# A macaron block on one core: shifted values copied by VectorE, gate columns interleaved, context matmuls in fours

## The chip, the core and the metric

The kernel runs on one core of a Trainium2 chip. The metric is the device time of one execution in microseconds (us). Three executions of the kernel before took 1535.06, 1535.08 and 1535.86 us, median 1535.08.

## The reference

The input x is 16 batches of 512 positions with 256 features, in fp32. Each batch passes through a half-weighted mixture-of-experts layer, a windowed attention, and the same mixture of experts again:

```python
x = x + 0.5 * ffn(layernorm(x))
x = x + attn(layernorm(x))
x = x + 0.5 * ffn(layernorm(x))
# ffn, E = 8 experts, K = 2 chosen, hidden size h = 128
shared = silu(X @ sW1 + sb1) @ sW2 + sb2
logits = X @ routing_W.T + expert_bias
activation = sqrt(softplus(logits))
top_vals, top_idx = top_k(activation, 2)
combine = sum(one_hot(top_idx) * top_vals)            # one weight per position and expert, 6 of 8 zero
y[e] = silu(X @ rW1[e] + rb1[e]) @ rW2[e] + rb2[e]
ffn = shared + sum_e combine[:, e] * y[e]
# attn, 16 heads of 16, window of 64 positions up to and with the query's own
scores = q . k_window / 4, masked before position 0
ctx = softmax(scores) @ v_window ;  attn = ctx @ Wo
```

## The kernel before

**Numbers.** Most matmuls are made three times: an operand is split into a high part (fp32r) and the rest, and `three` (L1081) multiplies high by high, low by high and high by low. ScalarE makes the high part, VectorE or GpSimd the low part.

**Stages of a batch.** A step has a name and a batch. The first expert layer has the prefix p, the second q. On TensorE `X` transposes the normed input, `L` makes the logits, `C` transposes the gate columns, `H0` to `H8` are the first matmuls of the shared and the eight routed experts (6 matmuls of 512 columns each), and `Y0` to `Y8` the second (12 of 256 columns each, all into the accumulator `yb`). At `Y4` four more matmuls add the second biases, by `cft` (the transposed gates) and `b2s`. The attention has `aX` (transposes), `Q00` to `Q11` (queries and keys), `V0` and `V1` (values), and for 16 groups j, which are 2 halves of the heads by 8 windows of 64 queries: `S` (scores, 4 matmuls), `P` (4 transposes of the probabilities) and `U` (context). `O0` and `O1` are the output projection.

**Around them.** VectorE's `mx` subtracts the maximum, adding the mask, ScalarE's `ex` is the exponential, `ri` and GpSimd's `pn` normalise, `P` transposes into the one PSUM buffer `ptb`, and ScalarE's `ph` copies that into one of four buffers `pt` (NPT = 4). `S` writes the one buffer `sb_`, so that S of the next group waits for the whole `mx` of this one. `cth` and `ctl` read the context `cxb`, of which there is also only one.

**U.** The context of one group is 8 matmuls of 32 by 64 in four column strips of the array, one head of a pair after the other. The trace has two records for each. A `U` step makes UG = 2 groups: U1, U3, ... U15 are 8 steps for each batch.

**Shifted values.** A window reaches over two blocks of 128 positions. `va` holds the values by blocks, `vb` the same values shifted by 64 positions. The step `VS` on the queue of SyncE (L598 to L607) fills `vb` from `va` with two DMAs. The U steps from the third group of a half on wait for it (L1171).

**Gates.** VectorE's `R2` (L986 to L1002) puts the eight combine weights of each position into `cfs[128, 4, 128]`, in columns 0 to 7, 32 to 39 (rounded), 40 to 47 (the rest) and 48 to 55, with ones in 56 and 57. `C` transposes each of the four tiles of positions, so a PSUM bank of 128 by 512 results. ScalarE's `cr` copies 8 rows of it to `cfrow`, SyncE's `pG1` or `qG1` writes them to memory and `sp0` to `sp7` read each back, broadcast to 128 partitions, as `gate`. `ct` copies the whole bank to `cft`. In the very first and very last expert layer (`by_pe`) the broadcast is made by TensorE instead: `B0` to `B7`, one matmul of 512 columns each (L1220), copied out by ScalarE's `K`.

**Order.** The instructions of each engine stand in lists written out by hand. HEAD is the start, ORDER the loop, in which the number after the dash is the distance in batches, and TAIL the end, with the batch after the equals sign. About three stages of neighbouring batches are interleaved on TensorE: the attention of one, the first layer of the next, the second layer of the one before. `Z`n and `Zg`n are fillers: n transposes of the identity, two records each, that nothing reads. They stand in HEAD and TAIL alone: Z 112 and Zg 61.

```python
for w in range(j % NW - UG + 1, j % NW + 1):                 # U, L1175
    for hd in range(2):
        for r in range(NP):
            mm = nc.tensor.matmul(cxb[32 * r:32 * r + 32, w, :], v[:, hd, blk, ...], pt[:, k, ...], ...)
```

Of the kernel before, what the change touches and what calls it, by code (L numbers as in the profile page):

```python
# [29 lines left out]
pgh3-4 ex5-5 pgh4-4 ph3-5 qxh0-6 ex6-5 pt6-4 qxh1-6 pgh5-4 ph4-5 pgh6-4 ex7-5 ph5-5 qen-6 pt7-4 pt8-4 ex8-5  # L30
pgh7-4 qt0-6 ph6-5 pgh8-4 qcr-6 ex9-5 qct-6 qgh0-6 pN2-3 qt1-6 ph7-5 qt2-6 ex10-5 cth0-5 pxh0-3 qgh1-6
qgh2-6 pxh1-3 ex11-5 qt3-6 aN2-4 qt4-6 ph8-5 qgh3-6 axh0-4 ph9-5 axh1-4 pen-3 qgh4-6 ex12-5 qh00-4 qh01-4
ph10-5 ex13-5 qt5-6 qt6-6 qgh5-6 qgh6-6 qh10-4 qh11-4 ph11-5 qt7-6 ex14-5 ph12-5 qgh7-6 ex15-5 ph13-5 vh0-4
qt8-6 pt0-3 ph14-5 pcr-3 pct-3 qgh8-6 pgh0-3 ph15-5 ex0-4
# [1251 lines left out]
```

## Time and profile before

| | |
|---|---|
| median of three runs | 1535.08 us |
| span of the profiled execution | 1534.7 us |
| TensorE matmuls busy | 1500.8 us (98%), 13997 records |
| VectorE busy | 1159.2 us (76%) |
| ScalarE busy | 1132.0 us (74%) |
| GpSimd busy | 802.3 us (52%) |
| granted TensorE clock, mean of the span | 0.998 |

Matmuls overlap in the array, so a record is longer than the time until the next one starts. How fast TensorE works is read from starts: the distance from one start to the next. Busy shares tell only that something was in the array.

### The profile page before, as it was taken

How to read it: one execution, taken by the hardware profiler on the slowest of the kernel's cores; microseconds unless marked ns; L12 is line 12 of the kernel's file. 1: busy time of each engine (PE TensorE's matmuls, PEld its weight loads, DVE VectorE, ACT ScalarE, POOL GpSimd, SP SyncE). 2: the span in 40 equal slices, each digit the busy share in tenths (PEclk: the TensorE clock that was granted, in tenths of full speed). 3: DMA queues.
4: the chain of work that ended last, by engine and by line, in shares of the span. 5: the costliest groups of instructions: out<-in, count | busy, mean ns of one | idle time of the engine just before them, and what ended most of it. 6: DMA issues, size and time to landing. Idle time of an engine off the chain costs nothing.

```text
span 1534.7 us, 41465 instructions
## 1 busy us (share of the span) xinstructions
PE 1500.8 (98%) x13997; PEld 1355.1 (88%) x13997; DVE 1159.2 (76%) x4773; ACT 1132.0 (74%) x3416; POOL 802.3 (52%) x794
## 2 busy tenths in 40 slices
...
GB/s 120 32 190 148 151 112 192 84 180 132 98 173 106 193 98 149 144 105 185 92 182 117 131 133 122 188 84 180 130 98 174 109 187 82 141 120 129 128 57 28
DMA packets 264408, 199.66 MB, mean 130 GB/s; under 512 B 150875, under 2 KB 220934, under 8 KB 264198
## 3 DMA queue, kind: packets, MB, share of 16 engines
...
q8 instruction: 112, 1.84, 0.5%
q14 instruction: 98, 0.80, 0.2%
...
## 4 chain that ended last, share of the span: by engine, by line
PE 62%; DVE 14%; SPq 6%; issue 6%; DMA 4%; ACT 4%; POOL 4%; DVEq 0%; POOLq 0%; ACTq 0%
PE gb L1083 8%; PE gb L1085 8%; PE gb L1084 8%; PE yb L1083 6%; PE yb L1085 6%; PE yb L1084 6%; PE ptb L1161 5%; PE sb_ L1152 4%; SPq L594 3%; PE cxb L1180 3%; DMA gate<-gates_pair 2%; POOL gl L687 2%; DVE pr L949 2%; SPq L589 2%; PE gb L1202 2%
## 5 line engine op out<-in xcount | busy, mean ns | idle before, releaser
L687 POOL TENSOR_TENSOR gl<-ag,gh 128x512 fp32r<-128x512 f32 x288 | 387.4, 1350 | 309.8 <-ACT gh L790 305.9
L743 ACT ACTIVATE pr<-pr,mx 128x128 f32<-128x128 f32 x1024 | 397.2, 392 | 37.9 <-DVE mx L949 34.3
L670 POOL TENSOR_TENSOR pr<-pr,rinv 128x512 f32<-128x512 f32 x256 | 277.9, 1092 | 230.5 <-DVE rinv L957 229.1
L1083 PE MATMUL yb<-w2h,gh 128*128 128x256 f32 x1152 | 334.1, 290 | 3.3 <-POOL gl L687 2.8
L1084 PE MATMUL yb<-w2h,gl 128*128 128x256 f32 x1152 | 321.5, 279 | 0.0
L1085 PE MATMUL yb<-w2l,gh 128*128 128x256 f32 x1152 | 321.5, 279 | 0.0
L949 DVE CUSTOM_DVE_ANT_0 pr<-sb_,mask 128x128 f32<-128x128 f32 x1024 | 236.1, 286 | 71.8 <-PE ptb L1161 47.4
L805 ACT ACTIVATE tt<-gb,b1half 128x512 f32<-128x512 f32 x288 | 195.8, 681 | 117.3 <-PE gb L1085 101.2
L1083 PE MATMUL gb<-xh,w1h 128*128 128x512 f32 x576 | 241.4, 419 | 2.7 <-DVE ag L1021 2.5
L790 ACT ACTIVATE gh<-ag 128x512 fp32r<-128x512 f32 x288 | 178.8, 627 | 85.4 <-DVE ag L1027 51.7
L1021 DVE SCALAR_TENSOR_TENSOR ag<-gb,b,gate 128x512 f32<-128x512 f32 x256 | 188.7, 745 | 66.7 <-ACT tt L805 34.5
L1027 DVE SCALAR_TENSOR_TENSOR ag<-tt,ag 128x512 f32<-128x512 f32 x288 | 229.1, 803 | 3.6
L1085 PE MATMUL gb<-xl,w1h 128*128 128x512 f32 x576 | 227.7, 395 | 0.0
L1084 PE MATMUL gb<-xh,w1l 128*128 128x512 f32 x576 | 226.7, 394 | 0.0
L1083 PEld LDWEIGHTS yb<-w2h,gh 128*128 128x128 f32 x1152 | 216.4, 188 | 11.0 <-POOL gl L687 7.1
L1084 PEld LDWEIGHTS yb<-w2h,gl 128*128 128x128 f32 x1152 | 216.6, 188 | 2.5
L1085 PEld LDWEIGHTS yb<-w2l,gh 128*128 128x128 f32 x1152 | 216.1, 188 | 0.0
L743 ACT ACTIVATION_READ_ACCUMULATOR pr<-pr,mx 128x1 f32 x1024 | 194.8, 190 | 0.0
L749 ACT ACTIVATE pt<-ptb 128x512 f32<-128x512 f32 x256 | 149.9, 586 | 45.8 <-PE ptb L1161 45.4
L1152 PE MATMUL sb_<-ks,qs 128*128 128x128 f32 x1024 | 153.9, 273 | 9.4 <-DVE mx L949 7.4
L1161 PE MATMUL ptb<-ident,pr 128*128 128x128 f32 x1024 | 158.4, 277 | 1.5 <-POOL pr L670 0.9
L1152 PEld LDWEIGHTS sb_<-ks,qs 128*128 128x128 f32 x1024 | 137.1, 190 | 21.4 <-DVE mx L949 11.9
...
## 6 DMA issues: line engine op xcount, KB each, us to landing
...
ks<-qk_dram SPq DMA_DIRECT2D x256, 128.0 KB, 2.9
qs<-qk_dram SPq DMA_DIRECT2D x512, 64.0 KB, 2.5
...
vb<-va SPq DMA_DIRECT2D x32, 384.0 KB, 7.5
...
```

Of the source, the lines that this page charges most:

```text
L670: nc.gpsimd.tensor_tensor(pr[:, k], pr[:, k], rinv[:, k, :].unsqueeze(2).to_broadcast([P, NP, P]), ALU.mult).then_inc(a_pn, 1)
L687: nc.gpsimd.tensor_tensor(gl[:, k, :], ag[:, k, :], gh[:, k, :].bitcast(F32), ALU.subtract).then_inc(f_gl, 1)
L743: nc.scalar.activation(pr[:, k, r, :], pr[:, k, r, :], ACT.Exp, bias=mx[:, k, r:r + 1], scale=-1.0, accum_out=rsum[:, k, r:r + 1]).then_in ...
L805: nc.scalar.activation(tt[:, g % NTT, :], bank("%sH%d" % (s[0], e), b), ACT.Tanh, bias=b1half[:, e:e + 1], scale=0.5).then_inc(f_t, 1)
L949: nc.vector.tensor_tensor_reduce(out=pr[:, k, r, :], in0=sb_[:, r, :], in1=mask[:, min(j % NW, 1), :], scale=-SCALE, scalar=3e38, op0=ALU. ...
L1021: nc.vector.scalar_tensor_tensor(ag[:, k, :], hbk, b1[:, e:e + 1], gate[:, m, :], ALU.add, ALU.mult).then_inc(f_a, 1)
L1027: nc.vector.scalar_tensor_tensor(ag[:, k, :], tt[:, g % NTT, :], 1.0, ag[:, k, :], ALU.add, ALU.mult).then_inc(f_g, 1)
L1083: nc.tensor.matmul(dst, ah, bh, start=start, stop=False, **kw)
L1084: nc.tensor.matmul(dst, al, bh, start=False, stop=False, **kw)
L1085: return nc.tensor.matmul(dst, ah, bl, start=False, stop=stop, **kw)
L1152: mm = nc.tensor.matmul(sb_[:, r, :], qs[:, w // 4, r, w % 4].rearrange("p h q -> p (h q)"), ks[:, r, k0:k0 + P], start=True, stop=True)
L1161: mm = nc.tensor.transpose(ptb[:, r * P:(r + 1) * P], pr[:, k, r, :], ident[:])
```

## The change

- `VS` goes from SyncE to VectorE: two copies of 64 partitions by 768 values, from `va` to `vb`. The two DMAs fall away. The two heads' layout is unchanged but for some padding.
- `cfs` becomes `[128, 32, 4]` in memory: column c of tile t lies at 4c + t. The four groups of eight weights and the two ones take 26 of 32 columns, and all four tiles of positions stand in 128 columns. `C` is one transpose. `cft` is 128 by 128. `cr` copies 32 rows of 128, and one DMA writes them.
- `b2s` has a copy for each tile with the other tiles' rows zero, so the bias matmuls stay four of 256 columns. `B` becomes four matmuls of 128 columns with a selecting matrix for each tile.
- UG becomes 4: U3, U7, U11, U15, four steps for each batch instead of eight.
- All lists are new. Fillers are now Z 77 and Zg 38. At the end of the last layer Z30 has become Z4. `qT` of VectorE, which reads `yb` for the result, comes after `R2` of the last layer and no longer before `R1`.

```diff
 ORDER (TensorE, the loop)
-qY8-7 S1-5 U15-6 V1-5 pY0-4 S2-5 O0-6 P0-5 S3-5 pH1-4 P1-5 S4-5 pH2-4 O1-6 S5-5 pH3-4 U1-5 pH4-4 pY1-4 P2-5
-pH5-4 pH6-4 pY2-4 S6-5 P3-5 qX0-6 pY3-4 S7-5 qX1-6 pY4-4 U3-5 P4-5 qL-6 P5-5 pY5-4 S8-5 pH7-4 pY6-4 pH8-4
-U5-5 qH0-6 S9-5 P6-5 qC-6 S10-5 pY7-4 pY8-4 qH1-6 P7-5 qH2-6 pX0-3 U7-5 P8-5 qY0-6 S11-5 pX1-3 qH3-6 S12-5
...
+pH1-4 P0-5 S3-5 O0-6 pH2-4 P1-5 S4-5 pH3-4 O1-6 pY0-4 pH4-4 S5-5 pY1-4 P2-5 pH5-4 P3-5 pY2-4 S6-5 pH6-4 qX0-6
+pY3-4 qX1-6 S7-5 pY4-4 P4-5 qL-6 U3-5 pH7-4 pH8-4 pY5-4 P5-5 S8-5 qH0-6 pY6-4 S9-5 qC-6 P6-5 qH1-6 pY7-4 pY8-4
+P7-5 S10-5 pX0-3 qH2-6 S11-5 qY0-6 P8-5 U7-5 qH3-6 pX1-3 P9-5 qH4-6 S12-5 pL-3 qY1-6 aX0-4 S13-5 aX1-4 qY2-6
...
 ORDER (ScalarE)
+aN2-4 ex11-5 qgh3-6 ph9-5 cth0-5 axh0-4 axh1-4 pen-3 ph10-5 ex12-5 qh00-4 qh01-4 qgh4-6 qt5-6 ex13-5 ph11-5
...
 ORDER (VectorE)
-qT-7 ri0-5 mx1-5 ctl1-6 ri1-5 vl1-5 mx2-5 aR0-6 mx3-5 ri2-5 mx4-5 ri3-5 pa1-4 pg1-4 aR1-6 pa2-4 qN1-6 pg2-4
...
+mx2-5 ctl1-6 ri1-5 vl1-5 mx3-5 aR0-6 pa1-4 VS-5 pg1-4 ri2-5 mx4-5 pa2-4 pg2-4 ri3-5 aR1-6 pa3-4 qN1-6 pg3-4
...
 ORDER (SyncE)
-qsp4-7 qsp5-7 qsp6-7 qsp7-7 QW0-5 ST00-5 ST01-5 pG1-4 OUT-7 QW1-5 psp0-4 psp1-4 psp2-4 psp3-4 VS-5 ST10-5
+ST01-5 psp0-4 psp1-4 psp2-4 psp3-4 QW1-5 psp4-4 psp5-4 psp6-4 ST10-5 psp7-4 ST11-5 qG1-6 OUT-7 qsp0-6 qsp1-6
...
 TAIL (TensorE, its last lines)
-qY6=14 qX0=15 qX1=15 Zg1=14 qY7=14 qL=15 qY8=14 qH0=15 Z30=15 qY0=15 qC=15 qH1=15 qH2=15 qB0=15 qH3=15
-qB1=15 qB2=15 qH4=15 qB3=15 qH5=15 qB4=15 qB5=15 qY1=15 qH6=15 qY2=15 qB6=15 qB7=15 Zg1=15 qH7=15 qY3=15
+qY4=14 qH7=14 qH8=14 qY5=14 qX0=15 qX1=15 qY6=14 qL=15 qH0=15 qY7=14 qH1=15 qY8=14 qH2=15 Z4=15 qC=15 qB0=15
+qB1=15 qY0=15 qH3=15 qB2=15 qH4=15 qH5=15 qB3=15 qB4=15 qY1=15 qB5=15 qY2=15 qH6=15 qY3=15 qB6=15 qB7=15 qH7=15
...
-    CR = P
+    CR = 32
...
-        YB2, UG = 4, 2
+        YB2, UG = 4, 4
...
-        b2s = sb("b2s", [P, D], F32R)
+        b2s = sb("b2s", [P, NT, D], F32R)
...
-        cfrow = xn_flat[0:E, 2 * NT * E * E:]
+        cfrow = xn_flat[0:E * NT, 2 * NT * E * E:2 * NT * E * E + P]
...
-        cfs = sb("cfs", [P, NT, CR])
-        cft = sb("cft", [P, L], F32R)
+        cfs_ = sb("cfs", [P, CR, NT])
+        cfs = cfs_.rearrange("p c t -> p t c")
+        cft = sb("cft", [P, P], F32R)
...
+        def both(t, first):
+            return t.rearrange("p (h x) -> p h x", h=2)[:, :, first * D:(first + NBLK - 1) * D] \
+                .rearrange("p h (y i d) -> p h y i d", i=2, d=DH)[:, :, :, 0, :]
...
-                    sp.dma_start(gates[n % 2], cfrow).then_inc(f_g1, 16)
+                    sp.dma_start(gates[n % 2].rearrange("e (t l) -> (e t) l", t=NT), cfrow).then_inc(f_g1, 16)
...
-                    sp.wait_ge(a_vl, 2 * b + 2)
-                    wait(sp, a_pv, NJ * b - 1)
-                    sp.dma_start(vb[0:64, :, :, :].rearrange("p h b d -> p h (b d)"),
-                                 va[64:128, :, 0:NBLK - 1, :].rearrange("p h b d -> p h (b d)")) \
-                        .then_inc(a_vs, 16)
...
-                    nc.scalar.activation(cft[:], bank(s[0] + "C", b), ACT.Copy).then_inc(f_cth, 1)
+                    nc.scalar.activation(cft[:], bank(s[0] + "C", b)[:, 0:P], ACT.Copy).then_inc(f_cth, 1)
...
-                    nc.vector.tensor_copy(cfs[:, :, 32:32 + E].bitcast(F32R), cfs[:, :, 0:E]).then_inc(f_cf, 1)
-                    nc.vector.tensor_copy(cfs[:, :, 48:48 + E].bitcast(F32R), cfs[:, :, 0:E]).then_inc(f_cf, 1)
+                    nc.vector.tensor_copy(cfs[:, :, 2 * E:3 * E], cfs[:, :, 0:E]).then_inc(f_cf, 1)
+                    nc.vector.tensor_copy(cf2[:].bitcast(F32R), cfs[:, :, 0:E]).then_inc(f_cf, 1)
...
+                elif s == "VS":
+                    dve.wait_ge(a_vl, 2 * b + 2)
+                    wait(dve, a_pv, NJ * b - 1)
+                    nc.vector.tensor_copy(both(vb_, 0)[0:64], both(va_, 0)[64:P]).then_inc(a_vs, 1)
+                    nc.vector.tensor_copy(both(vb_, 0)[64:P], both(va_, 1)[0:64]).then_inc(a_vs, 1)
...
-                    for t in range(NT):
-                        mm = nc.tensor.transpose(tile[:, t * P:(t + 1) * P], cfs[:, t, :], ident[:])
-                    mm.then_inc(f_ct, 1)
+                    nc.tensor.transpose(tile[:, 0:P], cfs_[:, :, :].rearrange("p c t -> p (c t)"), ident[:]).then_inc(f_ct, 1)
...
-                    nc.tensor.matmul(spread_to(m), sel[:, m:m + 1].to_broadcast([P, P]), cft[:], start=True, stop=True) \
-                        .then_inc(f_gpe, 1)
+                    for t in range(NT):
+                        mm = nc.tensor.matmul(spread_to(m)[:, t * P:(t + 1) * P], sel[:, t, m:m + 1].to_broadcast([P, P]), cft[:],
+                                              start=True, stop=True)
+                    mm.then_inc(f_gpe, 1)
...
                         for t in range(NT):
-                            mm = nc.tensor.matmul(yb[:, t, :], cft[:, t * P:(t + 1) * P], b2s[:],
+                            mm = nc.tensor.matmul(yb[:, t, :], cft[:], b2s[:, t, :],
```

## Rows read from the trace of the kernel before

**Rows 1.** The stretch of ten whole batches: busy us (instructions) by engine.
```profile
297.60:1208.40 910.80, 901.84 (x8542) 816.10 (x8541) 710.70 (x2974) 695.76 (x2125) 494.79 (x480) 1.00 0.49 137
```
**Rows 2.** Waits of TensorE in that stretch: total us, times, longest.
```profile
PEld sb_ L1152 <- DVE mx L949: 8.9, 12, 1.0
...
PE yb L1083 <- POOL gl L687: 1.2, 5, 0.5
```
**Rows 3.** Groups of TensorE: gate transposes and both fillers; count | busy, mean ns.
```profile
L1096 PE MATMUL cxb<-ident 128*128 128x128 f32 x224 | 29.4, 291 | 5.2 <-POOL sel L627 5.2
...
L1210 PE MATMUL gb<-ident,cfs 128*128 128x128 f32 x128 | 19.6, 276 | 0.8 <-DVE cfs L1001 0.8
...
L1092 PE MATMUL gb<-ident 128*128 128x128 f32 x122 | 18.1, 281 | 0.0
```
**Rows 4.** Timeline of TensorE at one C step: start us, us, instruction.
```profile
778.97 0.60 PE L1210 MATMUL gb<-ident,cfs 128*128 128x128 f32 x4
779.32 0.36 PE L1083 MATMUL yb<-w2h,gh 128*128 128x256 f32 x1
779.52 0.28 PE L1084 MATMUL yb<-w2h,gl 128*128 128x256 f32 x1
779.64 0.28 PE L1085 MATMUL yb<-w2l,gh 128*128 128x256 f32 x1
```
**Rows 5.** Timeline of TensorE at one U step of two groups.
```profile
707.24 0.40 PE L1085 MATMUL gb<-xl,w1h 128*128 128x512 f32 x1
707.57 0.65 PE L1180 MATMUL cxb<-pt,va 128*32 128x64 f32 x32
708.15 0.50 PE L1083 MATMUL gb<-xh,w1h 128*128 128x512 f32 x1
708.49 0.40 PE L1084 MATMUL gb<-xh,w1l 128*128 128x512 f32 x1
```
**Rows 6.** Timeline of TensorE where two U steps stand side by side.
```profile
1422.40 0.43 PE L1180 MATMUL cxb<-pt,vb 128*32 128x64 f32 x16
...
1423.43 0.66 PE L1161 MATMUL ptb<-ident,pr 128*128 128x128 f32 x4
```
**Rows 7.** Timeline of TensorE at two B steps of the first layer.
```profile
27.51 0.40 PE L1220 MATMUL sb_<-cft,selr 128*128 128x512 f32 x1
27.75 0.39 PE L1220 MATMUL ptb<-cft,selr 128*128 128x512 f32 x1
```
**Rows 8.** Timeline of TensorE in the last layer: end of L, filler Z30, C.
```profile
1492.51 0.25 PE L1202 MATMUL gb<-rw,xl 128*128 128x8 f32 x1
...
1495.53 6.86 PE L1096 MATMUL cxb<-ident 128*128 128x128 f32 x60
...
1504.12 0.60 PE L1210 MATMUL gb<-ident,cfs 128*128 128x128 f32 x4
```
**Rows 9.** Timeline of VectorE and GpSimd there: the routing chain between L and C.
```profile
1496.03 1.29 DVE L1044 SCALAR_TENSOR_TENSOR axn<-yb,xres 128x512 f32<-128x512 f32 x2
1497.24 0.16 DVE L891 TENSOR_SCALAR zw<-en 128x8 f32<-128x8 f32 x1
...
1501.29 1.26 POOL L687 TENSOR_TENSOR gl<-ag,gh 128x512 fp32r<-128x512 f32 x1 [0.54 <-ACT gh L790]
1501.34 1.25 DVE L998 CAST cfs<-cfs 128x32 fp32r<-128x32 f32 x1
1502.50 0.17 DVE L999 CAST cfs<-cfs 128x32 fp32r<-128x32 f32 x1
...
1502.71 0.19 DVE L1001 TENSOR_TENSOR cfs<-cfs 128x32 f32<-128x32 f32 x1
```
**Rows 10.** Groups of VectorE: copies of 256 columns, from PSUM and within SBUF.
```profile
L933 DVE COPY va<-gb 128x256 f32<-128x256 f32 x32 | 13.5, 423 | 14.1 <-ACT va L737 13.0
...
L825 DVE CAST b2s<-pr 128x256 fp32r<-128x256 f32 x1 | 0.3, 322 | 0.0
```
**Rows 11.** DMA issues of SyncE for the shifted values: count, KB each, us to landing.
```profile
vb<-va SPq DMA_DIRECT2D x32, 384.0 KB, 7.5
```
**Rows 12.** Groups of ScalarE: the copy behind P and one of those behind C.
```profile
L749 ACT ACTIVATE pt<-ptb 128x512 f32<-128x512 f32 x256 | 149.9, 586 | 45.8 <-PE ptb L1161 45.4
...
L785 ACT ACTIVATE cft<-gb 128x512 fp32r<-128x512 f32 x32 | 18.3, 573 | 5.4 <-PE gb L1210 5.4
```

More of the change, by code:

```diff
@@ L30 @@
[L30 to L34, printed above, removed]
+ex1-5 pgh0-4 ph0-5 pt1-4 ex2-5 pt2-4 ex3-5 pt3-4 ph1-5 pgh1-4 ex4-5 pgh2-4 ph2-5 pgh3-4 pt4-4 pt5-4 qN2-6 pgh4-4
@@ L78 @@
-ex14=0 ph12=0 pt2=2 qh10=1 ex15=0 qh11=1 ph13=0 pgh2=2 vh0=1 ph14=0 pt3=2 pt4=2 ph15=0 pgh3=2 pgh4=2 cth1=0
-ex0=1 vh1=1 ex1=1 pt5=2 ex2=1 ph0=1 pt6=2 pgh5=2 ph1=1 qN2=0 pgh6=2 ex3=1 pt7=2 pt8=2 qxh0=0 ex4=1 ph2=1
-qxh1=0 pgh7=2 ex5=1 ph3=1 pgh8=2 ex6=1 ph4=1 qen=0 ex7=1 qt0=0 ph5=1 ex8=1 ph6=1 ph7=1 qcr=0 qct=0 cth0=1
-ex9=1 qgh0=0 pN2=3 qt1=0 ph8=1 aN2=2 qt2=0 pxh0=3 qgh1=0 ex10=1 qt3=0 pxh1=3 ph9=1 qgh2=0 qt4=0 ex11=1
-ex12=1 axh0=2 axh1=2 qgh3=0 qgh4=0 ph10=1 pen=3 ex13=1 qt5=0 ph11=1 qh00=2 qh01=2 ph12=1 qt6=0 ph13=1 qgh5=0
@@ new lines @@
+pgh4=1 ex1=0 pgh5=1 ex2=0 pt7=1 ph0=0 ex3=0 pgh6=1 ph1=0 pxh0=2 pt8=1 ex4=0 pxh1=2 pgh7=1 ph2=0 ex5=0 ph3=0
+pen=2 ex6=0 pgh8=1 ph4=0 ph5=0 pt0=2 ex7=0 ph6=0 ex8=0 aN2=1 pcr=2 ph7=0 axh0=1 pct=2 axh1=1 ex9=0 pgh0=2 cth0=0
+ex10=0 ph8=0 qh00=1 qh01=1 ex11=0 ph9=0 pt1=2 pt2=2 ex12=0 ph10=0 ex13=0 ph11=0 pgh1=2 qh10=1 pt3=2 ex14=0
+ph12=0 pgh2=2 qh11=1 pgh3=2 ph13=0 ex15=0 pt4=2 pt5=2 vh0=1 ph14=0 pgh4=2 ph15=0 ex0=1 cth1=0 vh1=1 ex1=1 pgh5=2
+ex2=1 pt6=2 ph0=1 pt7=2 ph1=1 qN2=0 ex3=1 qxh0=0 pgh6=2 qxh1=0 ph2=1 pt8=2 ex4=1 ph3=1 pgh7=2 ex5=1 ex6=1 ph4=1
@@ L176 @@
[L176 to L180 removed]
+ex1=11 pt1=12 vh1=11 cth1=10 pt2=12 ex2=11 ph0=11 ex3=11 pgh1=12 ph1=11 pt3=12 ex4=11 ph2=11 qN2=10 pgh2=12
@@ new lines @@
+pt4=12 qxh0=10 ex5=11 qxh1=10 ph3=11 pgh3=12 pt5=12 ex6=11 pgh4=12 qen=10 ph4=11 pt6=12 pgh5=12 pgh6=12 pt7=12
+ph5=11 ex7=11 pt8=12 ex8=11 qcr=10 qct=10 ph6=11 qt0=10 pgh7=12 ph7=11 pgh8=12 ex9=11 pN2=13 qt1=10 qgh0=10
+ex10=11 cth0=11 qt2=10 qgh1=10 qt3=10 ph8=11 qgh2=10 pxh0=13 aN2=12 qt4=10 ph9=11 axh0=12 pxh1=13 axh1=12
+ex11=11 ph10=11 ex12=11 qgh3=10 pen=13 qh00=12 ex13=11 qgh4=10 qt5=10 qh01=12 ph11=11 ex14=11 qgh5=10 qt6=10
+qt7=10 pcr=13 ph12=11 pct=13 ph13=11 vh0=12 qgh6=10 ex15=11 qgh7=10 qt8=10 pt0=13 qh10=12 ph14=11 qgh8=10
@@ new lines @@
+ph15=11 vh1=12 cth1=11 qh11=12 ex0=12 pt1=13 ex1=12 pgh0=13 pgh1=13 ph0=12 pt2=13 ex2=12 ex3=12 ph1=12 pt3=13
+ex4=12 pgh2=13 pt4=13 ph2=12 qN2=11 pgh3=13 qxh0=11 ph3=12 pgh4=13 pt5=13 pt6=13 qxh1=11 ex5=12 ex6=12 ph4=12
+pgh5=13 qen=11 pt7=13 ex7=12 pt8=13 pgh6=13 ph5=12 ph6=12 ex8=12 qcr=11 ph7=12 ex9=12 pgh7=13 qt0=11 cth0=12
+pgh8=13 ex10=12 qt1=11 ph8=12 qgh0=11 pN2=14 qt2=11 qct=11 ex11=12 pxh0=14 qgh1=11 ph9=12 qt3=11 aN2=13 pxh1=14
+qgh2=11 axh0=13 axh1=13 qgh3=11 qt4=11 ph10=12 qh00=13 qh01=13 ex12=12 qt5=11 ph11=12 ex13=12 qgh4=11 qgh5=11
```

418 lines of the change are left out of this document (202 added, 216 removed).

## The prediction

> **What bounds the kernel now.** I read the windows first: in the stretch of ten whole batches (910.8 us, so 91.1 us for each) TensorE has something in it for 901.8 us, VectorE for 710.7, ScalarE for 695.8, GpSimd for 494.8 [rows 1]. The clock column says 1.00, so no time is lost to a lower clock there. A busy share near 99% could still hide slow issue, so the second view is TensorE's waits in the same stretch. The longest one is `S` behind `mx`, 8.9 us in 12 times, and `Y` behind `gl` adds 1.2 us [rows 2]. Some 10 us of 911 are waits for others. The third view is the timeline of TensorE, start to start: matmul follows matmul at 0.12 us for 256 columns and 0.23 to 0.24 us for 512 [rows 4, 5, 7]. So in the middle of the kernel TensorE's own list is the time. What leaves that list is gained, as long as the others, who have 200 us of 911 free, still come in time. At the end it is different: there a chain through VectorE sets the time, and TensorE runs a filler of 6.86 us [rows 8].
>
> **Gate transposes.** 128 transposes become 32 [rows 3]. A block of four runs from 778.97 to 779.32, and the next matmul still takes 0.20 us until its successor starts, where 0.12 is usual [rows 4]: 0.35 + 0.08 = 0.43, so 0.109 us for each. 96 fewer are 10.5 us, all on TensorE's path. ScalarE's copy of the result, 0.57 us 32 times [rows 12], reads 128 instead of 512 columns, and the one of the gate rows likewise. Both are off the path and come out shorter by some 0.3 us each. I cost them at nothing, since ScalarE has spare time in the middle, and in the first and last layer they are two of many links. The gate DMA writes the same bytes in 32 rows instead of 8. It is hidden, as the gates come a stage before they are needed.
>
> **Context in fours.** This is the largest term. One step of two groups runs from 707.57 to 708.15, 0.58 us [rows 5]. Two such steps side by side take 1422.40 to 1423.43, 1.03 us [rows 6], so 2 x 0.58 - 1.03 = 0.13 us is the stop between them. Beyond that, each step is entered 0.33 us after the start of the last wide matmul instead of 0.23, and the first wide matmul behind it takes 0.34 instead of 0.23 [rows 5]. Going in and out costs 0.10 + 0.11 us more. One step fewer is worth 0.23 us (entry and stop alone) to 0.34 us. I take 0.31, nearer the upper end, since only what follows the step can shrink that last part. 128 steps become 64, and three pairs already stand side by side, so 61 x 0.31 = 18.9 us, with bounds 14.0 and 20.7.
>
> **Bias and broadcast.** The four bias matmuls keep count and width: nothing. `B` goes from 16 matmuls of 512 columns at 0.24 us [rows 7] to 64 of 128 columns. Fillers of that width follow each other at 6.86 / 60 = 0.114 us [rows 8]. 16 x (4 x 0.114 - 0.24) = +3.5 us, in the first and last layer. If they fall into waits there the cost is 0; I take all of it.
>
> **The end.** From the last `L` matmul (1492.51) to `C` (1504.12) are 11.6 us, with three steps of 1.4 us of useful work in them (Y8, H0, Y0) and the filler [rows 8], so 7.4 us are lost. The chain on VectorE contains `qT`, which holds it for 1.2 us (1496.03 to 1497.24), and ends at 1502.9 [rows 9]. The change puts `qT` behind the chain and five useful steps before `C` (H0, Y7, H1, Y8, H2, 7.0 us). `C` can then come 9.3 us after `L` instead of 11.6, and 2.3 us are lost. The gain is 7.4 - 2.3 = 5.1 us. Without a shorter chain it is 3.9. If the later steps wait for `B` and its copies after all, it is near 0.
>
> **Other fillers.** Besides Z30 to Z4 (26) there are 32 fewer fillers, two records each at 0.114 us: 7.3 us. A filler stands where a wait is expected, and taking it away gains only if the wait goes too. Bounds are 0 and 7.3; I take half, 3.6.
>
> **Shifted values.** The DMAs took 7.5 us to land [rows 11], and no row shows a U step that waited for them, so their going gains nothing on TensorE; it frees SyncE's queue before the keys' `ST10`. The two copies are new on VectorE. Copies of 256 columns take 0.32 us within SBUF and 0.42 us from PSUM [rows 10]; 32 columns take 0.17 [rows 9]. For 768 values that gives 0.6 to 1.3 us, so 1.2 to 2.6 us for each batch. Behind them in VectorE's list stand `pg1`, `ri2` and `mx4`, and for these wait `gh1`, `pn2` and, through `mx4`, `S5`. TensorE has O1, pY0 and two H steps, 5.6 us, between `S4` and `S5`, and that is the cover. Without it the whole price is 16 x 2.6 = 42 us. I take 0, because VectorE's free time is 20 us for each batch [rows 1].
>
> **The shared port.** At 1501.34 a copy of 32 columns took 1.25 us, beside GpSimd's `gl`, which ran from 1501.29 for 1.26 us. The next copy, with GpSimd idle, took 0.17 us [rows 9]. So such a copy can stand until GpSimd's operation ends, at a price of 1.1 us. The Trainium skill says this too (SBUF — State Buffer, "Who interferes with whom"): copies of VectorE can take a second port that belongs to GpSimd too, and whoever comes second waits for the other's whole operation. By that rule, the trace agrees, each copy of `VS` could also hold GpSimd back, and this speaks against moving the shift to VectorE.
>
> **Sum.** The profiled execution has a span of 1534.7 us, 0.4 below the median. 1534.7 - 10.5 - 18.9 - 5.1 - 3.6 + 3.5 = 1500.1, and with the 0.4 it is **1500.5 us**. In the middle this is a batch of 91.1 - 6 x 0.109 - 4 x 0.31 = 89.2 us.
>
> **Rivals.**
> *A merged context step makes ScalarE wait.* There are four `pt` buffers, and a step of four groups holds them all until it begins. `ph4` has to wait for the end of U3, directly behind P4, where now it waits for U1; `ph8`, `ph12` and the next `ph0` likewise. ScalarE works in order: behind `ph8` stand `qt3` and `pxh1`, behind `ph4` `pt7` and `pt8`, and for these TensorE waits. The single `ptb` also ties the next `P` to it. For it speaks that in the new list P8 stands directly before U7, 1.0 us long [rows 6], and the copy adds 0.59 us [rows 12]. Against it: 1.8 us of H3 and X1 follow before P9. If the 1.0 + 0.59 = 1.6 us reach TensorE once in each batch, 16 x 1.6 = 26 us of the gain are lost, and 13 if half of it does: 1508 to 1527 us, with 1514 as the middle.
>
> *The order gives back more.* The waits of `S` for `mx` go (9 us of the middle, some 14 over all), and all the filler time: 1500.5 - 7 - 4 = 1490, range 1484 to 1494.
>
> *The gain is taken by another chain.* If VectorE, with new work, cannot go below the present 91.1 us for each batch, the 1.9 us of each batch come back as waits of `S` for `mx`, and the fillers' time as waits too: 1500.5 + 16 x 1.9 + 3.6 = 1534.5, no difference. VectorE's 71.1 us of 91.1 speak against it.
>
> *Slower: VectorE's copies are held by GpSimd and hold `mx`.* Each copy at 1.3 us plus 1.1 us beside `gl` or `pn`, two for each batch: 4.8 us x 16 = 77 us, if the 5.6 us of cover are already used up by aR0, pa1 and pg1. Then 1500.5 + 77 = 1577. It turns the sign when more than 34.6 / 16 = 2.2 us of each batch is uncovered. With 3 us uncovered it is 1548. For it speaks the 1.25 us row; against it that GpSimd is busy only 54% of the time [rows 1], that the copy is probably nearer 0.6 us, and that the gap between two `S` is wide.
>
> *The change doesn't do what it says:* a step of four could still stop at every second group, because of the switch between `va` and `vb`. The two steps side by side contain that switch and do not stop [rows 6]. I fold this into the lower bound of 14.0 us: 1505.
>
> **How the numbers follow.** The sum holds, 1494 to 1508: 0.60. The order gives more, 1484 to 1494: 0.10. ScalarE waits at the merged steps, 1508 to 1530: 0.20. Another chain takes all, within 0.2% (1532 to 1538): 0.04. VectorE held, slower: 0.06. About 0.2%, 3 us, is what a measurement of this kernel can tell from no change. Faster by over 0.2% is 0.60 + 0.10 + 0.20 = 0.90. The range from 1489 to 1520 takes the first case, the nearer half of the second and most of the third, some 0.80.
>
> **What would show it.** C: 32 transposes in the group instead of 128. U: 64 steps, each about 1.03 us to the next start, and a batch of 89.2 us in the middle. The end: Z of 8 records instead of 60 and `C` some 9.3 us behind the last `L`. Shift: a copy line of 32 instructions with a mean of 0.6 to 1.3 us; a mean over 1.5 us would show the port. The prediction is wrong if TensorE's waits in the middle grow from 10 us to more than 20, seen as `S` behind `mx`, or as `P` or `H` behind ScalarE's `pt` copy.

## The result, and the profile after

The changed kernel takes 1578.6 us (median of four, 1572.4 to 1587.1) against 1535.1 for the kernel before. A fourth execution of the kernel before took 1640.4 us and is left out as a slow run. The ratio is 1.029, 95% interval 1.025 to 1.033. Forecast were 1500.5 us, range 1489 to 1520: the sign was wrong. The profiled execution took 1572.4 us, with a span of 1570.7. This is its page, first the span, then the line of busy times:

```profile
span 1570.7 us, 41167 instructions
...
PE 1497.5 (95%) x13833; PEld 1356.1 (86%) x13833; DVE 1269.7 (81%) x4813; ACT 1112.5 (71%) x3416; POOL 826.5 (53%) x791
```

VectorE is the surprise: 1269.7 us where it had 1159.2, 110 us more. The new copies account for 19. Below is the row of windows that answers to [rows 1]; it ends 2 us short of ten whole batches:

```profile
298.60:1235.60 937.00, 903.13 (x8423) 818.11 (x8423) 785.89 (x2971) 682.24 (x2117) 508.85 (x479) 0.99 0.45 125
```

Counted as in [rows 1], from one `aX1` (298.61) to the tenth behind it (1237.57), a batch takes 93.9 us where it took 91.1. TensorE was without work for 9 us of that stretch, now for 34. VectorE has gone from 710.7 to 785.9 us. The waits of TensorE in that stretch, which answer to [rows 2]:

```profile
PE gb L1206 <- DVE cfs L994: 18.8, 9, 2.2
PE sb_ L1149 <- DVE mx L942: 8.4, 10, 0.9
```

The first row is new: `C`, the transpose of the gate columns, waits 2.2 us once in nearly every batch for the end of VectorE's routing chain (`cfs`). Over the whole run the group has 30.3 us. First, though, what was to come off did come off. The groups of TensorE that answer to [rows 3], and one merged context step on the timeline, to be laid beside [rows 5]:

```profile
L1093 PE MATMUL cxb<-ident 128*128 128x128 f32 x154 | 20.9, 298 | 0.0
...
L1089 PE MATMUL gb<-ident 128*128 128x128 f32 x76 | 10.3, 279 | 0.0
L1206 PE MATMUL gb<-ident,cfs 128*128 128x128 f32 x32 | 10.1, 314 | 32.1 <-DVE cfs L994 30.3 <-DVE ag L1013 1.8
```
```profile
453.95 0.65 PE L1177 MATMUL cxb<-pt,va 128*32 128x64 f32 x32
454.42 0.41 PE L1177 MATMUL cxb<-pt,vb 128*32 128x64 f32 x16
454.64 0.41 PE L1177 MATMUL cxb<-pt,va 128*32 128x64 f32 x16
454.98 0.50 PE L1080 MATMUL gb<-xh,w1h 128*128 128x512 f32 x1
```

There are 32 transposes, 116 filler records fewer, and a step of four groups takes 1.03 us to the next start. By the prediction's terms, with all 116 fillers at 0.114 us (13 us), TensorE's own list has become 10.5 + 18.9 + 13 - 3.5 = some 39 us shorter, an estimate. The span is 36 us longer. So some 75 us have been added: waits between the instructions, and instructions at the lower clock.

**Where the 75 us are.** I counted TensorE's start-to-start distances against the usual one of each pair. Gaps at full clock went from 29 us to 81; 35 us of them stand before `C`, 17 before `S`. The excess in stretches of the lower clock went from 3 us to 22. That makes 71 of 75. Two rows of windows show such a stretch (columns: TensorE, its weight load, VectorE, ScalarE, GpSimd, then granted clock, DMA share, GB/s):

```profile
744.00:747.40 3.40, 0.66 (x4) 0.52 (x4) 2.65 (x13) 3.15 (x11) 3.32 (x5) 1.00 0.00 0
...
748.70:752.10 3.40, 3.40 (x13) 2.83 (x11) 2.89 (x14) 2.05 (x4) 2.34 (x2) 0.52 0.70 205
```

TensorE has almost nothing to do until 747.69, as `S` waited 0.89 us and `C` 2.22. Then it is busy without a gap, yet has 13 instructions in 3.4 us at a granted clock of 0.52, half speed, 1.2 GHz. Before, two such stretches summed to 6.8 us; now there are twelve with 47.8 us, and the six from 277.5 to 1032 us begin in or right behind a wait of `C`. Not every wait brings one: those that ended at 466.9, 654.7 and 842.5 us were as long, and no such stretch followed.

**Why `C` waits.** The timeline of VectorE and GpSimd between the end of `L` (453.77) and `C` (466.95), one batch:

```profile
455.00 0.42 DVE L871 TENSOR_TENSOR xn<-lg 128x256 f32<-128x256 f32 x1
455.45 1.41 DVE L872 TENSOR_TENSOR xn<-lg 128x256 f32<-128x256 f32 x1
456.89 1.40 DVE L873 TENSOR_TENSOR xn<-xn,before 128x256 f32<-128x256 f32 x1
458.32 1.15 DVE L874 TENSOR_TENSOR xn<-xn 128x256 f32<-128x256 f32 x1
...
464.68 1.27 DVE L985 SCALAR_TENSOR_TENSOR cfs<-rank,sq 128x32 f32<-128x32 f32 x1 [0.67 <-POOL sq L666]
465.85 0.23 DVE L985 SCALAR_TENSOR_TENSOR cf<-rank,sq 128x32 f32<-128x32 f32 x1
```
```profile
455.18 2.83 POOL L672 TENSOR_TENSOR gl<-ag,gh 128x512 fp32r<-128x512 f32 x2 [1.60 <-ACT gh L775]
457.96 1.23 POOL L655 TENSOR_TENSOR pr<-pr,rinv 128x512 f32<-128x512 f32 x1
462.50 2.14 POOL L666 TENSOR_TENSOR sq<-lp,phalf 128x8 f32<-128x8 f32 x1 [3.31 <-DVE lp L890]
464.62 1.26 POOL L672 TENSOR_TENSOR gl<-ag,gh 128x512 fp32r<-128x512 f32 x1
```

The three rank comparisons from 455.45 are equal in size to the one ahead of them, which took 0.42. Each now takes as long as the GpSimd operation beside it: `gl`, `gl`, `pn`. Behind the power (`sq`) the 32-column operation that forms `cfs` is held by the next `gl`, 1.27 us where the following one takes 0.23. That is 1.0 + 1.0 + 0.7 + 1.0 = 3.7 us in one chain. Before, GpSimd's last `gl` ended ahead of the comparisons, and its next operation was the power, from 456.90. The same batch in the kernel before:

```profile
451.28 1.28 POOL L687 TENSOR_TENSOR gl<-ag,gh 128x512 fp32r<-128x512 f32 x1 [0.44 <-ACT gh L790]
453.17 0.43 DVE L881 TENSOR_TENSOR xn<-lg 128x256 f32<-128x256 f32 x1
453.63 0.43 DVE L882 TENSOR_TENSOR xn<-xn,before 128x256 f32<-128x256 f32 x1
454.10 0.43 DVE L883 TENSOR_TENSOR xn<-xn 128x256 f32<-128x256 f32 x1
...
459.75 0.18 DVE L992 SCALAR_TENSOR_TENSOR cfs<-rank,sq 128x32 f32<-128x32 f32 x1
```

The chain ended 9.3 us behind the start of the last `L` matmul and now ends 13.1 us behind it. The rest of the chain changed too, but nearly cancels: an `ag` of 0.7 us now stands in it and the power takes 0.5 us longer, while VectorE no longer lets the finished power lie for 1.2 us. TensorE's work beside the chain has stayed the same, five wide steps and the small ones: from the last `L` to `C` 9.7 us before, without a wait, and 13.2 now with the waits in it. VectorE's groups show it over all 32 passes (mean ns; before, the same three comparisons had 493, 426 and 456, and the operation of L985 had 214):

```profile
L873 DVE TENSOR_TENSOR xn<-xn,before 128x256 f32<-128x256 f32 x32 | 32.1, 1004 | 1.1
L872 DVE TENSOR_TENSOR xn<-lg 128x256 f32<-128x256 f32 x32 | 27.5, 859 | 1.1
L874 DVE TENSOR_TENSOR xn<-xn 128x256 f32<-128x256 f32 x32 | 23.0, 719 | 1.1
L985 DVE SCALAR_TENSOR_TENSOR cfs<-rank,sq 128x32 f32<-128x32 f32 x32 | 21.6, 674 | 6.4 <-POOL sq L666 6.3
...
L1042 DVE COPY vb<-va 64x768 f32<-64x768 f32 x16 | 10.1, 632 | 0.5
L1043 DVE COPY vb<-va 64x768 f32<-64x768 f32 x16 | 8.9, 557 | 0.5
```

The Trainium skill has the rule in the section from which the prediction took only its part on copies (SBUF — State Buffer, "Who interferes with whom"): a VectorE instruction with two inputs in SBUF contends with a GpSimd instruction that reads SBUF, one with at most one SBUF input outside the fast modes doesn't. The rows agree. `ag<-gb,b,gate`, with one input in PSUM, has a mean of 745 ns before and 743 after.

### The profile page after: what moved, and what is told of

Read it like the earlier page. It is cut to its first block, busy times and chain, and to the rows that moved or that the text cites. A ratio compares the mean times of both kernels' runs of the same rounds, so it can differ in the third digit from the quotient of the medians.

```text
span 1570.7 us, 41167 instructions
## 1 busy us (share of the span) xinstructions
PE 1497.5 (95%) x13833; PEld 1356.1 (86%) x13833; DVE 1269.7 (81%) x4813; ACT 1112.5 (71%) x3416; POOL 826.5 (53%) x791
## 4 chain that ended last, share of the span: by engine, by line
PE 53%; DVE 22%; issue 12%; POOL 9%; ACT 4%; DMA 0%; ACTq 0%; DVEq 0%; POOLq 0%
PE gb L1080 9%; PE gb L1082 8%; PE gb L1081 8%; PE yb L1080 5%; PE yb L1081 5%; PE yb L1082 5%; PE ptb L1158 4%; PE sb_ L1149 4%; POOL pr L655 3%; POOL gl L672 3%; DVE ag L1019 3%; PE cxb L1177 2%; DVE ag L1013 2%; DVE pr L942 2%; POOL sq L666 2%
## 5 line engine op out<-in xcount | busy, mean ns | idle before, releaser
L655 POOL TENSOR_TENSOR pr<-pr,rinv 128x512 f32<-128x512 f32 x256 | 289.9, 1134 | 292.9 <-DVE rinv L950 292.7
L1080 PE MATMUL yb<-w2h,gh 128*128 128x256 f32 x1152 | 340.5, 296 | 3.1 <-POOL gl L672 2.9
L1081 PE MATMUL yb<-w2h,gl 128*128 128x256 f32 x1152 | 327.9, 285 | 0.0
L1082 PE MATMUL yb<-w2l,gh 128*128 128x256 f32 x1152 | 327.1, 284 | 0.0
L1019 DVE SCALAR_TENSOR_TENSOR ag<-tt,ag 128x512 f32<-128x512 f32 x288 | 261.2, 909 | 3.9
L1081 PE MATMUL gb<-xh,w1l 128*128 128x512 f32 x576 | 230.9, 401 | 0.0
L1080 PEld LDWEIGHTS yb<-w2h,gh 128*128 128x128 f32 x1152 | 221.1, 192 | 9.8 <-POOL gl L672 5.3
L1081 PEld LDWEIGHTS yb<-w2h,gl 128*128 128x128 f32 x1152 | 221.3, 192 | 3.0
L1082 PEld LDWEIGHTS yb<-w2l,gh 128*128 128x128 f32 x1152 | 220.4, 191 | 0.0
L1149 PE MATMUL sb_<-ks,qs 128*128 128x128 f32 x1024 | 157.6, 277 | 13.3 <-DVE mx L942 12.9
L1149 PEld LDWEIGHTS sb_<-ks,qs 128*128 128x128 f32 x1024 | 138.7, 192 | 24.5 <-DVE mx L942 18.4
```

Source lines behind the costliest of these rows:

```text
L655: nc.gpsimd.tensor_tensor(pr[:, k], pr[:, k], rinv[:, k, :].unsqueeze(2).to_broadcast([P, NP, P]), ALU.mult).then_inc(a_pn, 1)
L1019: nc.vector.scalar_tensor_tensor(ag[:, k, :], tt[:, g % NTT, :], 1.0, ag[:, k, :], ALU.add, ALU.mult).then_inc(f_g, 1)
L1080: nc.tensor.matmul(dst, ah, bh, start=start, stop=False, **kw)
L1081: nc.tensor.matmul(dst, al, bh, start=False, stop=False, **kw)
L1082: return nc.tensor.matmul(dst, ah, bl, start=False, stop=stop, **kw)
L1149: mm = nc.tensor.matmul(sb_[:, r, :], qs[:, w // 4, r, w % 4].rearrange("p h q -> p (h q)"), ks[:, r, k0:k0 + P], start=True, stop=True)
```

## The experiments

**Theory 1:** the new orders lay GpSimd's `gl` and `pn` beside the routing chain, VectorE's operations with two SBUF inputs are held there, and `C` waits. **Theory 2:** the new orders are out of step for another reason. **Theory 3:** the copies of the shifted values do it. In the diffs below, which are abridged, `-` and `+` show what the run changed against the kernel named.

**e1: the changed kernel with short GpSimd operations.**
```diff
- tensor_tensor(pr[:, k], pr[:, k], rinv ..., ALU.mult)
+ tensor_tensor(pr[:, k, :, 0:16], pr[:, k, :, 0:16], rinv ..., ALU.mult)
- tensor_tensor(gl[:, k, :], ag[:, k, :], gh[:, k, :] ..., ALU.subtract)
+ tensor_tensor(gl[:, k, 0:64], ag[:, k, 0:64], gh[:, k, 0:64] ..., ALU.subtract)
```


> The changed kernel with GpSimd's two big operations cut short: the low part gl covers 64 of 512 columns and the normalisation pn 16 of 128 columns of each head (the rest is left out, so the numbers computed are not the reference's). Theory 1, the shared port: the routing chain between L and C is long only because GpSimd's operations hold VectorE's two-input operations. Then L882 to L884 of the chain (the rank operations) fall back to 0.43 us, C follows the last L by some 10 us instead of 13.2, TensorE's 35 us of waits for C and most of the 49 us at the lower clock go: 1490 to 1505 us. Theory 2, the new lists: the chain stands at a bad place on VectorE whatever GpSimd does. Then the wait for C stays near 2.4 us for each batch and the time stays above 1550. Theory 3, the copies of the shifted values: no large change either, above 1550.

The other columns of `gl` and `pr` are not computed, so GpSimd does less work here. 1490.2 us (ratio 0.971, 0.970 to 0.973), a batch of 88.7 us. TensorE's waits for `C` and one comparison of VectorE:
```profile
PE gb L1208 <- DVE cfs L996: 0.7, 2, 0.6
```
```profile
L875 DVE TENSOR_TENSOR xn<-xn,before 128x256 f32<-128x256 f32 x32 | 13.6, 425 | 1.1
```
That is 88 us below the changed kernel. But shorter GpSimd operations also shorten every chain in which they are a link. So it needs its counterpart:

**e2: the kernel before with the same edit.**

> The control: the kernel before with the same two GpSimd operations cut short (64 of 512 and 16 of 128 columns, the rest left out). It measures what shorter GpSimd operations give a kernel whose chain met none of them. All theories: its middle is bound by TensorE's own list, so 1525 to 1535 us, with L to C unchanged at 9.7 us. If it falls by more than 20 us, the first run does not speak of the port alone.

1521.2 us (0.992, 0.990 to 0.994), 4 us below the range expected. The same relief is worth 14 us in the old order and 88 in the new one. And with GpSimd mostly out of the way the change itself is worth 1521.2 - 1490.2 = 31 us, of 34.6 forecast. In sum the terms were nearly right for a kernel with GpSimd's operations cut short.

**e3: `C` later in the new order,** behind `pY7`, and its copies behind `pgh8`, in the loop and batches 10 to 13.
```diff
- S9-5 qC-6 P6-5 qH1-6 pY7-4 pY8-4
+ S9-5 P6-5 qH1-6 pY7-4 qC-6 pY8-4
```


> The changed kernel with C of the second layer moved behind Y7 in TensorE's list (2.2 to 3.3 us later) in the loop and for batches 10 to 13, and ScalarE's copies of it (cr, ct) behind gh8. GpSimd and VectorE are as they were, so the collisions stay. Theory 1 and 2: the wait of 2.4 us at C goes, since 2.4 is less than 3.3, and the lower clock behind it with it: 1530 to 1550 us, unless the later gates become late for their experts. Theory 3, the copies themselves: no change, 1572 or more.

1616.1 us (1.054, 1.051 to 1.057): missed. `C` has only 6.3 us of waits left, but the gates come later and TensorE waits elsewhere, also 16.3 us for ScalarE's `pt` and 13.0 for `gl`:
```profile
PE gb L1079 <- DVE ag L1012: 24.6, 12, 2.8
PE sb_ L1148 <- DVE mx L941: 15.1, 18, 1.4
```
So the wait at `C` isn't a slot in the wrong place; the chain that it ends has no slack behind it either.

**e4, e5, e9: parts of the change in the old orders.** e5 has the interleaved gate columns alone (`CR = 32`, one transpose, `B` in four; UG = 2, shifted values by DMA), e9 the context in fours alone, e4 both.
```diff
- YB2, UG = 4, 2
+ YB2, UG = 4, 4      # e9, e4; U1, U5, U9, U13 leave TensorE's list, U11 of b = 13, 15 goes ahead of P13
```


> The lists of the kernel before, the shift left to SyncE and context steps of two; only the interleaved gates (one transpose, one transfer, B of 4 x 128 columns). It tells whether the gates or the merged steps made e4 slow. By the prediction's terms 1535.5 - 10.5 + 3.5 = 1528.5 us. If the slowness of e4 (1564) comes from the merged context steps, 1522 to 1535 here; if any shift of TensorE against GpSimd in hand-written lists brings waits, above 1540.

1557.8 us (1.014, 1.012 to 1.016): above 1540, with context steps of two.

> One part alone without the new lists: the lists of the kernel before, the shift left to SyncE's DMAs, but one gate transpose and context steps of four (U1, U5, U9, U13 are taken out of the list, U11 of batches 13 and 15 moved ahead of P13). By the terms of the prediction: 1535.5 - 10.5 (C) - 18.9 (U) + 3.5 (B) = 1509.6 us, range 1503 to 1518. If ScalarE waits at the merged steps (the rival of the prediction), 1520 to 1535. If these parts themselves were what made the changed kernel slow, above 1550.

1563.9 us (1.020, 1.017 to 1.022): missed by 54 us.

> The kernel before with one part of the change alone: context steps of four groups, in the old orders (every U1, U5, U9 and U13 of TensorE's list taken out, U11 of batches 13 and 15 ahead of P13); gate columns and shifted values as they were. If the part's price can be had in the old orders, its 18.9 us of issue come off: 1515 to 1522. If the old orders hold the engines in step so tightly that any moved step brings waits (as the run of gates alone at 1557.8 and that of gates and fours at 1563.9 suggest), the gain is eaten: 1532 to 1545, with TensorE waiting for VectorE's mx and ag and ScalarE's pt.

1542.5 us (1.003, 1.001 to 1.005), where 18.9 us of issue had been taken out. Its waits:
```profile
PE sb_ L1148 <- DVE mx L945: 12.7, 23, 1.1
...
PE gb L1206 <- DVE cfs L997: 5.1, 14, 1.5
PE yb L1079 <- POOL gl L683: 4.7, 19, 0.5
PE ptb L1157 <- ACT pt L745: 2.9, 9, 0.7
```
In the kernel before these were 7.4 us (12 times), 0.8, 2.8 and 0.6. The saved time turns into many small waits, and a batch takes 90.8 instead of 91.1 us, where 4 x 0.31 = 1.2 less were forecast. `C` shows how: a `U` step fewer between `L` and `C` makes TensorE arrive sooner, while the routing chain still takes its 9.3 us, so TensorE waits 0.3 us for it in each batch. In the old order `C` starts only 0.4 us behind the end of its chain, and of the 16 `S` of a batch two stand 0.1 and 0.2 us behind the end of their `mx` and one waits for it. So neither part brought its price in the old orders, and this was missing from the prediction. Why the gates alone cost 22 us (e5) isn't settled: VectorE's waits for the gate DMA went from 12.0 to 24.5 us and the stretches of the lower clock from 6.8 us to 20.5, but what comes first I did not separate.

**e6: e4 with e1's short GpSimd operations.**

> The kernel of e4 (old lists, gates, context steps of four) with GpSimd's two big operations cut short as in e1 (64 of 512 and 16 of 128 columns, the rest left out). Theory 1, GpSimd beside VectorE: the waits that e4 got are again ones behind GpSimd, so it falls by more than the 14 us by which the kernel before fell in e2, to 1490 to 1505 us. Theory 2, ScalarE waiting at the merged steps: e4's 29 us stay, so 1535 to 1550.

1556.6 us (1.014, 1.013 to 1.016), 7 us below e4 and outside both ranges. In the old order the holds by GpSimd are not the reason, as theory 1 would have had it for e4. The 88 us of e1 belong to the new orders.

**e7: the changed kernel, `gl` and `pn` each as two halves.**
```diff
- gl[:, k, :] = ag[:, k, :] - gh[:, k, :]
+ for c in (0, 256): gl[:, k, c:c+256] = ag[:, k, c:c+256] - gh[:, k, c:c+256]
```


> The changed kernel with each of GpSimd's two big operations made as two of half the columns (all of it is computed). The port is then held for some 0.7 us at a time instead of 1.3. Theory 1: a two-input operation of VectorE that collides waits half as long, the rank operations L872 to L874 have means near 0.7 us instead of 0.86 to 1.0, the wait for C falls from 2.4 to some 1 us, and the time to 1540 to 1560 us. If a second half operation gets the port again before VectorE, the means stay and the time too, or it is slower by GpSimd's overhead: 1572 to 1590.

1556.5 us (1.015, 1.012 to 1.018), 22 below the changed kernel with all work in it. The comparisons beside GpSimd:
```profile
455.01 0.85 DVE L876 TENSOR_TENSOR xn<-lg 128x256 f32<-128x256 f32 x1
...
456.77 0.84 DVE L878 TENSOR_TENSOR xn<-xn 128x256 f32<-128x256 f32 x1
```
Each took 0.84 instead of 1.40. A held operation waits for one GpSimd operation, whatever its own size: half the operation, about half the wait. The way from `L` to `C` is 12.3 us instead of 13.2. What has gone is the 0.9 us that `S` waited ahead of `C`; `C` itself still waits 2.2 us, where some 1 us was expected.

**e8: the changed kernel with the shifted values by DMA again.**

> The changed kernel with the shift given back to SyncE's two DMAs, ahead of ST10, and off VectorE. Theory 1 (the routing chain beside gl and pn): VectorE gets 1.2 us of each batch back, but the chain and its collisions stay: 1560 to 1580 us. Theory 3 (the copies on VectorE are the cause): near 1500 us.

1584.7 us (1.032, 1.030 to 1.034), no faster than with the copies and 5 us above theory 1's range. Theory 3 has fallen, and with it my rival of 1577 us, which had the time nearly right and the place wrong.

**e10: the equality tile of the ranks in PSUM,** in the bank of the logits; order and work as in the changed kernel.
```diff
- eq = xn_flat[:, NT*E*E:2*NT*E*E]
+ eq = bank("L")[:, 2*NT*E:2*NT*E + NT*E*E]     # the bank is given back behind the ranks
```


> The changed kernel with all its work and its order; only the tile of the routing's equality comparison lies in PSUM (in the bank of the logits, which is given back when the ranks are done) and no longer in SBUF, so that two of the four comparison operations per layer have no second SBUF input beside GpSimd's. Theory 1 (GpSimd's gl and pn stretch VectorE's rank chain between L and C): these operations fall from 0.72-1.00 us to about 0.4-0.5 us, the way from L to C from 13.2 to about 10.5 us, TensorE's wait for C from 2.4 us a batch to under 0.5, 1530 to 1548 us in all. Rival (the new order starts the chain late or puts too little of TensorE's work beside it, whatever the operations take): 1570 or more.

1554.5 us (1.012, 1.009 to 1.016), 24 below the changed kernel. The chain, and GpSimd beside it:
```profile
449.39 1.40 DVE L874 TENSOR_TENSOR gb<-lg 128x256 f32<-128x256 f32 x1
450.83 0.43 DVE L875 TENSOR_TENSOR gb<-gb,before 128x256 f32<-128x256 f32 x1
451.30 0.42 DVE L876 TENSOR_TENSOR xn<-xn,gb 128x256 f32<-128x256 f32 x1
```
```profile
449.12 2.83 POOL L673 TENSOR_TENSOR gl<-ag,gh 128x512 fp32r<-128x512 f32 x2 [1.60 <-ACT gh L776]
```
This is the cleanest evidence. L875 and L876 run beside the same `gl` (449.12 to 451.95) in 0.43 and 0.42 us with one input in PSUM. L874, with both inputs in SBUF and only its output in PSUM, is still held for 1.40. The way from `L` to `C` fell to 11.5 us. The size of the gain was forecast a little high: 1554.5 is outside 1530 to 1548, as `C` still waits 1.7 us, where under 0.5 was expected.

**e11: softplus ahead of the ranks** in the second layer.
```diff
- qLr-6 qLq-6 pa7-4 qR1-6
+ qLr-6 qR1-6 qLq-6 pa7-4
```


> The changed kernel with all its work; in the second layer's routing VectorE computes the softplus (nine operations of 8 columns) ahead of the ranks and no longer behind them, so that GpSimd's power starts earlier and the ranks run beside it. Theory 1 by the chain's parts: power starts some 2 us earlier, the ranks then run in GpSimd's idle stretch at 0.42 us each, L to C 11 to 11.5 us, wait for C under 1 us a batch: 1540 to 1560 us. If the softplus's small operations are each held by a GpSimd operation as the comparisons were, nothing is won: 1570 to 1585.

1581.2 us (1.030, 1.026 to 1.034): no gain, the second branch. Now it is the 8-column operations that meet `gl` and `pn`:
```profile
458.54 1.15 DVE L881 TENSOR_SCALAR zw<-en 128x8 f32<-128x8 f32 x1 [0.28 <-ACT en L759]
459.72 0.20 DVE L882 RECIPROCAL zw<-zw 128x8 f32<-128x8 f32 x1
459.96 0.98 DVE L883 SCALAR_TENSOR_TENSOR en<-en,zw 128x8 f32<-128x8 f32 x1
460.97 0.96 DVE L884 SCALAR_TENSOR_TENSOR zw<-en 128x8 f32<-128x8 f32 x1
```
Three operations of 0.17 us each (`TENSOR_SCALAR` 0.16) took 3.1 us, 2.6 more than their own time, about as much as the holds of the three large ones (2.7).

**e12: e10 and e11 together.**

> The changed kernel with both of the edits before, PSUM tile for the equality comparison and softplus ahead of the ranks. Theory 1: L to C 9.8 to 10.5 us, no wait for C left in the middle batches, few stretches of the lower clock: 1510 to 1535 us, faster than the kernel before if the way is under 10 us. Rival (order): 1570 or more.

1564.7 us (1.018, 1.016 to 1.021), missed, and worse than e10 alone. The bank of the logits is now held behind the softplus as well, and TensorE's next use of it waited 20.7 us in 12 times for `xn`.

**e13: also the logits copied to PSUM,** so that no comparison has two SBUF inputs (one operation of 0.20 us more).
```diff
+ tensor_copy(bank("L")[:, 2*NT*E:3*NT*E], lg)
- lj = lg ...
+ lj = bank("L")[:, 2*NT*E:3*NT*E] ...
```


> The changed kernel with all its work and its order; as in the run before with the equality tile in PSUM, and the logits are also copied to PSUM (one more operation of 32 columns, some 0.2 us), so that none of the rank comparisons has two SBUF inputs. Theory 1: all four comparisons at 0.42-0.45 us beside GpSimd's gl, the way from L to C 13.2 - 2.7 + 0.2 = 10.7 us and what is left of TensorE's wait for C (about 1 us a batch) is the first operation behind the power, still held by GpSimd's next gl: 1535 to 1550 us. Rival (the length of the comparisons isn't what holds C): the wait stays at 2 us and the time at 1554.

1539.8 us (1.003, 1.002 to 1.005): 39 us below the changed kernel, without a change of its order. From `L` to `C` 11.2 us, a batch of 90.5; `C` still waits 1.4 us.

**e14: e13, and GpSimd's list with `prs` ahead of `pgl7`,** so that the first operation behind the power meets no `gl`.
```diff
- qzz0-6 pgl7-4 prs-3 pgl8-4
+ qzz0-6 prs-3 pgl7-4 pgl8-4
```


> The kernel of e13 with one pair of GpSimd's list exchanged in the repeated batches: behind the power comes prs (small operations) and then pgl7, so that the operation that forms cfs meets no gl. Theory 1: that operation falls from 1.27 to 0.2-0.4 us, L to C 9.6 to 9.9 us as in the kernel before, the wait for C under 0.4 us a batch and hardly a stretch of the lower clock in the middle: 1510 to 1535 us, faster than the kernel before. Rival: the gl that now comes 2 us later holds Y7 or Y8, TensorE waits there for GpSimd, 1540 or more.

1536.5 us (1.001, 0.999 to 1.002), 42 us below the changed kernel. Parts of the chain again:
```profile
448.03 0.43 DVE L875 TENSOR_TENSOR gb<-gb,lg 128x256 f32<-128x256 f32 x1
448.49 0.43 DVE L876 TENSOR_TENSOR gb<-gb,before 128x256 f32<-128x256 f32 x1
448.96 0.42 DVE L877 TENSOR_TENSOR xn<-xn,gb 128x256 f32<-128x256 f32 x1
...
450.54 0.57 DVE L885 TENSOR_SCALAR zw<-en 128x8 f32<-128x8 f32 x1
...
455.01 0.22 DVE L988 SCALAR_TENSOR_TENSOR cfs<-rank,sq 128x32 f32<-128x32 f32 x1 [0.67 <-POOL sq L667]
```
The comparisons and the operation that forms `cfs` have their own length, `L` to `C` is 10.1 us, and TensorE waits 0.3 us where it waited 2.2. Two smaller delays stay in the chain: the `TENSOR_SCALAR`, which takes 0.16 us alone, is held by `pn` for 0.4 us, and the power takes 2.14 us as in the changed kernel. A batch takes 90.3 us instead of 93.9, and between 298 and 1000 us there is no stretch of the lower clock any more. The time is 1.5 us above the range that I had given; the second branch came in part (waits of `Y` for `gl` rose from 2.5 us in e13 to 7.9).

**e15: control, the kernel before with the edit of e13.**

> Control: the kernel before with the same edit as e13. Its comparisons stand in a stretch without a GpSimd operation (0.42 us each), so theory 1 expects nothing: 1532 to 1542 us. Rival (PSUM or the bank held longer helps or harms by itself): more than 0.5% off.

1540.7 us (1.005, 1.003 to 1.006). Where no GpSimd operation stands beside the comparisons, PSUM wins nothing. It loses a little, since the bank is held longer (`H` waited 8.0 us for `xn`). The gain in e13 is therefore the holds' going, not PSUM's.

No version beats the kernel before with all work in it. e14 ties with it.

## Why the prediction was wrong

**What bounds the kernel: half right.** TensorE's own list was the time of the middle. But I concluded that whatever leaves it is gained as long as the others, "who have 200 us of 911 free, still come in time". Free time is a mean over a batch. The chain from `L` to `C` had no more than about 0.4 us of slack, with 9.7 us of TensorE's work over it, and some `S` behind `mx` had less: e9 took 18.9 us of issue out, by the same estimate, and got nothing back. This step failed first, even before any order was changed.

**Gate transposes, context in fours, `B`, fillers: right in count, and nearly in sum.** 32 transposes, 64 steps at 1.03 us [rows 5, 6], 116 filler records fewer. The single prices were not measured one by one; from e2 to e1 the whole change is worth 31 us.

**The end: short of the forecast.** `C` of the last pass came 10.0 us behind the last `L` instead of 9.3, 1.6 us of them a wait for `cfs`; before it was 11.6.

**Shifted values: right.** The copies took 0.63 and 0.56 us, the lower end of 0.6 to 1.3, and e8 shows that they cost nothing.

**The shared port: this is the step that decided the sign.** The prediction had the row (1.25 us beside `gl`, 0.17 without) and the part of the rule on copies, and applied both only to the operation that the diff adds. The diff also remade all the orders, and thereby laid operations that were there already beside others. Nothing in the sum stood for that. In the rival the collision was put on `VS`, its wait on `mx`; it took place in the routing chain, and `C` waited. Its size: 3.7 us of holds in the chain, 2.2 us of wait at once for `C`, and 2.8 us more for each batch in the end. Of the 78 us between the forecast and the result, 42 go when the holds in this chain go (e14). So the runs show that these holds turned the sign from a tie to slower. That the forecast gain would have come without them they do not show.

**The clock: not priced.** "No time is lost to a lower clock there" was true of the kernel before and was left standing for the kernel after. Behind many of the waits for `C` the granted clock fell to 1.2 GHz for a while, and that cost 19 us more than before. So a wait cost more than its length.

**The rivals.** ScalarE at the merged steps did not come: `P` and `U` waited 1.8 and 0.3 us for `pt`. "The gain is taken by another chain" (0.04) named the mechanism that e9 shows in the old order, and the wrong chain; I had refuted it with a busy share, 71.1 of 91.1 us. The sign that I named, waits above 20 us in the middle, appeared (34 us without work), but in `C`, which wasn't among those named.

What stays open: why the gates alone cost 22 us in the old order (e5), and the 48 us of span between e14 and e1. The latter lie in the start (9 us), the middle (13) and above all from the twelfth batch on (27), where `C` still waits up to 5 us in a pass; e1 leaves out most of GpSimd's work, so part of it is no loss that an order could win back. One candidate stands in VectorE's largest operation with two inputs in SBUF, which e13 and e14 did not touch:

```profile
L1022 DVE SCALAR_TENSOR_TENSOR ag<-tt,ag 128x512 f32<-128x512 f32 x288 | 273.9, 953 | 3.9
```

Its mean was 803 ns before and 909 in the changed kernel, is 953 here in e14, and 685 in e1. How much of that reaches TensorE no run separates.
